# A fused conditional block on eight cores: order of copies and requests in the first half, and a split last tile

**Trace summary.** How to read it: one execution, slowest core, us unless ns; L and a number is a source line. 1 busy time by engine, 2 the same in 40 slices (tenths; PEclk the granted TensorE clock), 3 DMA queues, 4 the chain that set the end, 5 groups by cost and what they waited for, 6 DMA issues and landing times.

```text
span 376.0 us, 6249 instructions; the slowest of 8 cores (371.7 to 376.0 us)
## 1 busy us (share of the span) xinstructions
PE 362.6 (96%) x2110; PEld 244.3 (65%) x2110; DVE 198.0 (53%) x572; ACT 191.4 (51%) x547; POOL 156.8 (42%) x270
## 2 busy tenths in 40 slices
PE   8878799999999999999999999999999999999995
PEld 3347457444544444777777777777777787777773
DVE  5872664445545516677676667677676661002001
ACT  5141576488879745656666565656666661000000
POOL 6797746366755251864461717364460000000000
PEclk9999999999999999999999999999999999999999
DMA  7698928799998051246023150605159693000000
GB/s 136 181 252 211 304 83 226 268 241 337 314 303 304 9 171 55 67 159 190 35 81 146 40 186 2 224 3 183 42 169 285 224 308 136 0 0 28 2 0 28
DMA packets 21913, 55.73 MB, mean 148 GB/s; under 512 B 3225, under 2 KB 12250, under 8 KB 19322
## 3 DMA queue, kind: packets, MB, share of 16 engines
q1 hardware_dynamic: 15818, 35.85, 32.1%
q0 software_dynamic: 5600, 19.43, 15.8%
q10 hardware_dynamic: 464, 0.06, 0.1%
HBM read 54.73 MB, written 0.61 MB: 147 GB/s over the span
## 4 chain that ended last, share of the span: by engine, by line
PE 60%; DVE 1%; issue 0%; ACT 0%
PE bank L927 15%; PE bank L941 15%; PE bank L903 14%; PE bank L912 8%; PE bank L929 4%; PE bank L913 2%; PE bank L883 1%; PE bank L949 1%; PE bank L891 0%; ACT sm_t L1024 0%; DVE sm_t L1101 0%; DVE x L1128 0%; DVE new_v L1081 0%; DVE sm_t L1113 0%; DVE rope L1089 0%
## 5 line engine op out<-in xcount | busy, mean ns | idle before, releaser
L857 PE MATMUL bank<-wqkv,keys 128*128 128x512 f32 x160 | 72.4, 595 | 2.0 <-DVE keys L533 2.0
L1024 ACT ACTIVATE sm_t<-sm_t,nm_t 128x544 f32<-128x544 f32 x64 | 47.8, 748 | 40.2 <-DVE nm_t L1106 39.9
L927 PE MATMUL bank<-pt_t,wqkv 128*128 128x128 f32 x512 | 67.7, 275 | 0.0
L790 POOL COPY keys<-wqkv 128x256 f32 x112 | 43.1, 434 | 56.5 <-issue 56.5
L903 PE MATMUL bank<-keys,q 128*128 128x512 f32 x128 | 66.2, 600 | 0.0
L1032 ACT ACTIVATE pt_t<-bank 128x512 f32<-128x512 f32 x64 | 37.7, 589 | 50.9 <-PE bank L913 50.7
L927 PEld LDWEIGHTS bank<-pt_t,wqkv 128*128 128x128 f32 x512 | 62.2, 192 | 0.8
L941 PE MATMUL bank<-wqkv,q 128*128 128x512 f32 x128 | 55.6, 595 | 0.0
L912 PEld LDWEIGHTS bank<-ident,sm_t 128*128 128x128 f32 x256 | 31.8, 141 | 34.2 <-issue 31.3
L941 PEld LDWEIGHTS bank<-wqkv,q 128*128 128x128 f32 x128 | 39.3, 309 | 15.7 <-DVE q L1119 0.8
L857 PEld LDWEIGHTS bank<-wqkv,keys 128*128 128x128 f32 x160 | 28.7, 190 | 31.5 <-issue 30.8
(11 more groups left out here) (156 smaller groups left out, 469.6 us busy)
## 6 DMA issues: line engine op xcount, KB each, us to landing
wqkv<-in_wqkv SPq DMA_DIRECT2D x12, 1024.0 KB, 15.8
wqkv<-in_k_pages SPq DMA_DIRECT2D x8, 1024.0 KB, 16.2
wqkv<-in_wo SPq DMA_DIRECT2D x8, 1024.0 KB, 12.5
q<-kpad SPq DMA_DIRECT2D x4, 304.0 KB, 6.1
wqkv<-in_wb_t SPq DMA_DIRECT2D x1, 1024.0 KB, 9.1
wqkv<-kpad SPq DMA_DIRECT2D x3, 304.0 KB, 9.1
wqkv<-kpad SPq DMA_DIRECT2D x1, 576.0 KB, 9.2
keys<-in_xr SPq DMA_DIRECT2D x1, 512.0 KB, 5.2
```

The lines of the kernel that those rows point to most:

```text
L790: last = pool.tensor_copy(stage[:, b % K_RING, i:i + 1], cache[:, bass.ds(page, 1)])
L857: last = pe.matmul(pJ[u % len(pJ)].rearrange("p g d -> p (g d)"), x[:, c], weights[:, n % W_RING, c], start=(c == 0), stop=(c == LC - 1))
L927: pe.matmul(out, vg[:, b % 2, c, D * g:D * (g + 1)], pt[:, j, P * c:P * (c + 1)], start=(c == 0), stop=False)
L1024: act.activation(sm[:, i % 3], sm[:, i % 3], ACT.Exp, bias=nm[:, i % 3:i % 3 + 1], scale=SCALE, accum_out=den[:, i % 4:i % 4 + 1]).then_in ...
```

**Timings so far.**

| | before |
|---|---|
| median of 3 runs | 379.75 us (377.72 to 444.16) |
| the profiled execution's own time | 378.14 us |
| its span, slowest core | 376.0 us (the eight cores: 371.7 to 376.0) |
| PE busy | 362.6 us (96%) |
| DVE, ACT, POOL busy | 198.0, 191.4, 156.8 us |
| DMA rate in the slices 56.4 to 65.8, 65.8 to 75.2, 75.2 to 84.6 us | 226, 268, 241 GB/s |
| DMA engines busy in these slices | 0.8, 0.7, 0.9 |

**Task.**

```python
x = x + ssm_convolution(x)           # kernel K (32 x 512) from log_dt, A, C; causal convolution, + x*D, cut at a length
x = x + x @ base_weight.T + base_bias + (x @ A[id].T) @ B[id].T
x = x + paged_attention(x)           # Wq, Wk, Wv, RMS norm with q_norm_w and k_norm_w, rope,
                                     # softmax over 512 cached keys and 32 new ones, Wo
x = x + einsum('bct,bcd->bdt', x, weights[condition])
...
def _rmsnorm(t, w):
    var = jnp.mean(t * t, axis=-1, keepdims=True)
    return t * jax.lax.rsqrt(var + EPS) * w
```

**Change tried.** Six moves. VectorE leaves the first linear layer's sums (`leave_x2(0, 0)`, `leave_x2(0, 1)`) ahead of the copies of tiles 4 and 5. The norm weights come as one row, and TensorE spreads them over the partitions by a product with a row of ones; ScalarE scales them on the way out of PSUM. ScalarE leaves `a_t` after the copies of tiles 0 and 1. Toeplitz tile 7 is requested behind weight block 2 instead of ahead of it. `keyno` and `same` are requested behind weight block 6 in the main phase's loop (`W_RING + 2`) instead of ahead of the loop. The last output tile passes the mixing step and is stored as two halves of 256 columns (`PIECES`).

```diff
 KEYS = NPP * PSIZE
 KC = KEYS // P
 STEPS = B * HK
+PIECES = (0, 0, L), (1, 0, L // 2), (1, L // 2, L)
 EPS = 1e-6
 SCALE = float(D) ** -0.5
 NEG = -1e30
...
     lags, at = scratch(late, at, NL)
     warm, at = scratch(late, at, 1)
     norm_w, at = scratch(late, at, 2, D)
+    one_row, at = scratch(late, at, P)
+    norm_row, at = scratch(late, at, 2 * D)
+    one_row, norm_row = one_row[0:1], norm_row[0:1]
     thr, at = scratch(late, at, 1)
     half_pi, at = scratch(late, at, 1)
     keep, at = scratch(late, at, P)
...
     pc = [bank[2][:, 0:3 * P], bank[3][:, 0:P], bank[6][:]]
     p_x1t = [bank[4][:, 0:3 * P], bank[5][:, 0:P], bank[1][:]]
     conv_out = [pc[i][:, P * (g - lo):P * (g - lo + 1)] for i, (lo, hi) in enumerate(CONV_PARTS) for g in range(lo, hi)]
+    p_norm = bank[1][:, 0:2 * D]
     p_at, p_h = bank[6], [bank[7][:, 0:P], bank[6][:, 0:P]]
     pz = [bank[o // 2][:, P * (o % 2):P * (o % 2 + 1)] for o in range(LC)]
...
     at_turned, at_ready, h_done, h_masked = sem("at_turned"), sem("at_ready"), sem("h_done"), sem("h_masked")
     z_done, bias_in = sem("z_done"), sem("bias_in")
     k_link, pool_link = sem("k_link"), sem("pool_link")
-    parts_ready = sem("parts_ready")
+    parts_ready, one_set, norm_spread, norm_left = sem("parts_ready"), sem("one_set"), sem("norm_spread"), sem("norm_left")
     rope_angle, rope_trig = sem("rope_angle"), sem("rope_trig")
     rows_in_dram = lambda g: HP if g in WHOLE else QP
...
         sp.dma_start(consts, io["consts"]).then_inc(consts_in, 16)
         sp.dma_start(ints[:], io["ints"]).then_inc(ids_in, 16)
         sp.dma_start(seq[:], seq_src).then_inc(seq_in, 16)
+        sp.dma_start(norm_row, io["norm_w"].rearrange("k d -> (k d)").unsqueeze(0)).then_inc(norm_in, 16)
         sp.dma_start(xr_in_order, io["xr"].rearrange("p (h c b) -> p h c b", h=S, c=LC)).then_inc(xr_in, 16)
         sp.dma_start(m.ident[:], io["ident"]).then_inc(ident_in, 16)
         sp.dma_start(skip[0:2 * LA], io["skip"].rearrange("p (f u n) -> p f u n", f=2, u=2)).then_inc(skip_in, 16)
...
             sp.dma_start(m.wqkv[:, n * LC * L:(n + 1) * LC * L], io["wqkv"][W_ORDER[n]]).then_inc(m.w_in[n], 16)
         load_w(0)
-        sp.dma_start(norm_w, io["norm_w"].unsqueeze(0).broadcast_to([P, 2, D])).then_inc(norm_in, 16)
         for g in range(NG // 2, TILES - 1):
             load_toep(sp, g)
         load_w(1)
-        for g in range(TILES - 1, NG):
-            load_toep(sp, g)
+        load_toep(sp, TILES - 1)
         load_w(2)
+        load_toep(sp, TILES)
         sp.wait_ge(conv_done, NG // 2)
         load_w(3)
...
         ints_of = lambda name: ints_f[:, INT_AT[name]]
         pool.memset(zeros, 0.0).then_inc(zeros_set, 1)
         pool.memset(half_pi, HALF_PI).then_inc(half_pi_set, 1)
+        pool.memset(one_row, 1.0).then_inc(one_set, 1)
         pool.memset(xr[:, :, 0:LC - 1], 0.0).then_inc(xr_ready, 1)
...
         link(copy(m.mix_idx[:], cond))
         link(copy(m.lens[:], ints_of("seq_len")))
-        pool.wait_ge(norm_in, 16)
-        link(ts(norm_w, norm_w, float(D) ** 0.5, None, ALU.mult))
+        pool.wait_ge(norm_left, 1)
         pool.wait_ge(rope_trig, 1)
         h = D // 2
         sin, cos, sin_neg = rope_t[:, 0], rope_t[:, 1], rope_r[:, 0]
...
         waves(1)
         copy = lambda o, i: act.activation(o, i, ACT.Copy)
         store_kernels(act, 1, 1)
+        act.wait_ge(norm_spread, 1)
+        act.activation(norm_w.rearrange("p k d -> p (k d)"), p_norm, ACT.Copy, scale=float(D) ** 0.5).then_inc(norm_left, 1)
+        for g in range(2):
+            spread_kernels(act, copy, g)
         act.wait_ge(at_turned, 1)
         act.activation(a_t.rearrange("p c n -> p (c n)"), p_at[:], ACT.Copy).then_inc(at_ready, 1)
-        for g in range(2):
-            spread_kernels(act, copy, g)
         leave_x1t(act, copy, 0)
         leave_x1t(act, copy, 1)
         act.wait_ge(rope_angle, 1)
...
         mask_h(0)
         dve.wait_ge(bias_in, 16)
         for i in range(2):
-            spread_half(dve, 4 + i)
             leave_x2(0, i)
-        for g in range(6, NG):
+        for g in range(4, NG):
             spread_half(dve, g)
         def second_half(step):
...
                                          w[rows, f, k, hs].rearrange("p h a -> p (h a)"),
                                          trig[rows, f, k, hs, LA:], start=(k == 0), stop=(k == 1))
             last.then_inc(k_ready, 1)
+        pe.wait_ge(one_set, 1)
+        pe.wait_ge(norm_in, 16)
+        pe.wait_ge(krow_ready, 2)
+        pe.matmul(p_norm, one_row, norm_row, start=True, stop=True).then_inc(norm_spread, 1)
         pe.wait_ge(ident_in, 16)
         pe.wait_ge(rows_in, 32)
         for c in range(LC):
...
         def linear(k):
             pe.wait_ge(wb_ready, LC)
+            if k == 0:
+                pe.wait_ge(norm_left, 1)
             for o in range(LC):
                 for c in range(LC):
                     pe.matmul(pz[o], wb[:, c, P * o:P * (o + 1)], x1t[:, k, c].rearrange("p b q -> p (b q)"),
...
     pX = [bank[i] for i in (5, 7)]
     p_rows = [bank[i] for i in (0, 1)]
     table = [nc.gpsimd.alloc_register(f"page{i}") for i in range(NPP)]
-    pW, pM = [bank[i] for i in (6, 0)], [bank[i] for i in (3, 2)]
+    pW, pM = [bank[i] for i in (6, 0)], [bank[i] for i in (3, 2, 4)]
     x2v_ready, proj_done, rotated, summed, squared, rstd_step, rstd_ready = (sem(n) for n in (
         "x2v_ready", "proj_done", "rotated", "summed", "squared", "rstd_step", "rstd_ready"))
...
             sp.dma_start(cache[:, n * i:n * (i + 1)],
                          io["k_pages"][n * i * D:n * (i + 1) * D].rearrange("(j d) n -> d j n", d=D)).then_inc(cache_in, 16)
-        sp.dma_start(m.keyno[:], io["keyno"].broadcast_to([P, KEYS])).then_inc(m.keyno_in, 16)
-        sp.dma_start(m.same[:], io["same"].rearrange("p (b s) -> p b s", b=TB)).then_inc(m.same_in, 16)
         sp.dma_start(m.pages[:], io["ints"][0:1, INT_AT["pages"]]).then_inc(m.pages_in, 16)
         sp.wait_ge(m.conv_done, NG)
         free_early = LATE - W_RING
...
             if n == W_RING:
                 sp.wait_ge(m.x2t_ready, 2 * NT)
                 sp.wait_ge(m.tables_ready, 1)
+            if n == W_RING + 2:
+                sp.dma_start(m.keyno[:], io["keyno"].broadcast_to([P, KEYS])).then_inc(m.keyno_in, 16)
+                sp.dma_start(m.same[:], io["same"].rearrange("p (b s) -> p b s", b=TB)).then_inc(m.same_in, 16)
             if free_early + n - W_RING < KC_PIECES:
                 load_pages(free_early + n - W_RING)
...
             if g == WO_EARLY:
                 sp.wait_ge(v_in[(B - 1) % 2], 16 * KC * (B // 2))
             sp.dma_start(wo[:, REP * g:REP * (g + 1)], io["wo"][:, REP * g:REP * (g + 1)]).then_inc(wo_in[g], 16)
-        for t in range(NT):
-            sp.wait_ge(out_ready, t + 1)
-            sp.dma_start(io["out"][t], m.x2[:, t]).then_inc(stored, 16)
-        sp.wait_ge(stored, 16 * NT)
+        for n, (t, lo, hi) in enumerate(PIECES):
+            sp.wait_ge(out_ready, n + 1)
+            sp.dma_start(io["out"][t][:, lo:hi], m.x2[:, t, lo:hi]).then_inc(stored, 16)
+        sp.wait_ge(stored, 16 * len(PIECES))
     def gpsimd(pool):
         def gather(out, name, idx, done):
...
                                  start=(h == 0), stop=(h == HQ - 1))
             last.then_inc(wo_done, 1)
-        def mix(t):
+        def mix(n):
+            t, lo, hi = PIECES[n]
             pe.wait_ge(diag_ready, t + 1)
-            pe.wait_ge(added, t + 1)
+            pe.wait_ge(added, n + 1)
             pe.wait_ge(pt_ready, STEPS)
-            pe.matmul(pM[t][:], diag[:, t].rearrange("p b s -> p (b s)"), m.x2[:, t],
+            pe.matmul(pM[n][:, 0:hi - lo], diag[:, t].rearrange("p b s -> p (b s)"), m.x2[:, t, lo:hi],
                       start=True, stop=True).then_inc(mixed, 1)
         for u in range(NU):
...
         mix(0)
         project_out(1)
         mix(1)
+        mix(2)
     def scalar(act):
         def squares(r):
...
             dve.tensor_copy(q[:, g:g + GH, b].rearrange("p g s h -> p g (s h)"),
                             pO[half % 2][:].rearrange("p (g n) -> p g n", g=GH)).then_inc(ot_ready, 1)
-        def add_out(t):
+        def add_out(n):
+            t, lo, hi = PIECES[n]
             dve.wait_ge(wo_done, t + 1)
-            dve.tensor_tensor(m.x2[:, t], pW[t][:], m.x2[:, t], ALU.add).then_inc(added, 1)
-
-        def add_mix(t):
-            dve.wait_ge(mixed, t + 1)
-            dve.tensor_tensor(m.x2[:, t], pM[t][:], m.x2[:, t], ALU.add).then_inc(out_ready, 1)
+            x = m.x2[:, t, lo:hi]
+            dve.tensor_tensor(x, pW[t][:, lo:hi], x, ALU.add).then_inc(added, 1)
+
+        def add_mix(n):
+            t, lo, hi = PIECES[n]
+            dve.wait_ge(mixed, n + 1)
+            x = m.x2[:, t, lo:hi]
+            dve.tensor_tensor(x, pM[n][:, 0:hi - lo], x, ALU.add).then_inc(out_ready, 1)
         for r in range(NR):
             rotate(r)
...
```

(2 more changed lines are left out.)

**Outcome.** Slower: a run takes 5.0% more time than it did.

| | before | after |
|---|---|---|
| median | 379.33 us (4 runs, 377.72 to 444.16) | 397.98 us (4 runs, 397.02 to 398.32) |
| ratio, with its 95% interval | | 1.0502 [1.046, 1.0545] |
| span of the profiled execution, slowest core | 376.0 us (core 0) | 395.1 us (core 4) |
| TensorE busy | 362.6 us (96%) | 364.9 us (92%) |

The kernel became 5% slower. TensorE's work hardly changed (2.3 us more busy time), so the 19.1 us of span are time in which it stood still, or ran at a lower clock.

A forecast was written before the change was run, and what follows sets the result against it. TensorE was taken as the bound, busy 96% of the span from 39.6 us to the end. 378.5 us plus 12 for the stall less 1 for the gains gave 389.5 us, range 383 to 396.

The forecast's parts named there:

- this chain: GpSimd waits for `same` to build diagonals after root(4), root(5) stands behind it, and turn(5) behind root(5): some 12 us of stall.
- The stall would be 12 us: Before turn(5) on TensorE: turn(5) at 93 to 94 us instead of 81, a stall nothing later takes up.
- The 4 us: On GpSimd after `same` lands: the diagonals, a root (1.04 us and its addition) and four norms of 0.41, about 4 us.
- The landing: `same`, requested at 77.2 us behind some 5.3 MB at about 255 GB/s, lands at about 90 us, 13 us after its request.
- the prediction's other way out: In the transfer queue: `same`, only 64 KB, overtakes the blocks, lands near 80 us, stall about 4 us, time about 380 us.
- Nothing else would follow from the stall: After turn(5): the sum adds 12 us for the stall and no further loss behind it.
- Leaving the first linear layer's sums first: Before unit 0: TensorE idles 2.0 us until VectorE has left the sums; leaving them first gives most of that back.
- the prediction's caveat: Before unit 0: the gain may be lost, as tile 7 lands behind 1 MB of weights and VectorE's first rotation follows its copy.
- The split end: At the end: half of the last 0.69 us addition, and half of the steps beside it, go, about 0.7 us.

**Why the direction was forecast rightly, and the size was not.**

The main cause: `same`, 64 KB that only the mixing step, from 362 us on, needs, is requested some 48 us later than before, into the busiest stretch of the transfer queue, while GpSimd's program still waits for it between two steps of the running chain of norms, root(4) and root(5) (root(r) is GpSimd's step for the norm of unit r, turn(r) the step of TensorE that needs it). GpSimd stood still for 19.5 us, and TensorE, whose next step was turn(5), for 16.8. With the two requests of the key numbers and of `same` alone put back, the kernel took 1.0026 [0.9999, 1.0053] of the time before; with these two requests alone moved in the kernel before, 1.0531 [1.0405, 1.0657]; and with them moved there but GpSimd's wait moved as well, from r = 4 to r = 16 of its loop, 1.0073 [1.0038, 1.0108]. The transfer's lateness is thus nearly harmless, and the wait's place in an engine's program makes it a stall.

The prediction named this chain and forecast a slower kernel, 389.5 us with a range to 396; the kernel took 397.98. The steps one by one:

- *The stall would be 12 us, because `same` would land at about 90 us and turn(5) follow some 4 us later.* The 4 us were right (95.4 to 99.2 us). The landing was the mis-sized term, and the main error: it came at 95.4 us. Unit 6, whose end frees the request, was done 1.3 us later than assumed, and from there to the landing it took 16.8 us, where 13 were forecast. In bytes: the rate was right (255 GB/s assumed, 260 measured from the request of weight block 4 at 70.7 us to 95.4 us), but 6.4 MB moved in that time instead of 5.3. The forecast left out the 0.26 MB of the key numbers, which go ahead of `same`; some 0.8 MB more were other transfers of the same stretch, which it did not count.

  The request itself was made at 83.3 us and not at 77.2, since SyncE's issue of the weight block and of the key numbers ahead of it took 1.84 and 2.79 us (key numbers 0.60 before). That the 12.1 us from request to landing lie near the 13 forecast is therefore a coincidence. Nor is the slow issue the main part of the error: on four other cores of the same execution these issues took 0.34 to 0.93 us, and `same` landed 13.7 to 15.9 us after the request of block 6, against 15.3 to 16.8 us on the four cores with slow issues, in the mean 1.4 us more. As far as these cores show, most of what SyncE lost in issuing, the transfer did not have to wait again afterwards.

  The Trainium skill, in "DMA: Bandwidth & Descriptors", section "Queues, rings and completion order", says that each transfer engine takes the descriptors of a ring in order. The trace agrees: 64 KB behind megabytes took 12.1 us, and the prediction's other way out, in which they overtake the weights and land near 80 us, did not come.
- *Nothing else would follow from the stall.* Left out was the clock. The granted clock was 0.50 from 90 to 100 us, in which TensorE stood still until 99.2, and the turn and the projection behind the pause took 1.11 and 4.81 us instead of 0.66 and 3.60: 1.6 us from turn(5) to turn(6). The Trainium skill, in "TensorE: Matmul & The Clock Gate", section "HAM oscillation — how this bites in real kernels", tells of waits behind which the next work starts at the low clock; the trace agrees, with these numbers.
- *Leaving the first linear layer's sums first would give most of 2.0 us back before the first projection (unit 0), if tile 7 did not take it again; the sum counted 1 us for this and the end together.* This term was wrong in sign. The 2.02 us were read on the slowest core; on five of the eight cores of the kernel before, unit 0 waited for nothing, on the others 0.4, 1.2 and 2.0 us. And VectorE's copies of Toeplitz tiles 4 and 5, put back behind the sums, made their convolutions wait 1.1 to 1.3 us: from unit 0 to the first turn, turn(0), it took 14.7 to 15.7 us before, and 16.1 to 16.3 once requests and tile 7 were early again. Tile 7 behind a weight block took its part as well, as the prediction's caveat had it: in the changed kernel turn(0) waited 2.4 us on the slowest core, 2.2 and 0.5 on two others and nothing on the other five. Together turn(0) was 1.3 us later than before on the slowest core, not earlier. With requests and tile 7 early, the kernel that keeps the rest of the change took 0.9994 [0.9969, 1.002] of the time before, so no gain clear of noise is left; the interval has room for about 1 us either way.
- *The split end would win about 0.7 us.* It did, in the trace: 0.5 us from turn(5) to the last addition once the 1.6 us of low clock are taken out, and 0.2 us of the store.

The sum as it came: 1.3 for the late turn(0), 16.9 for the pause, 1.6 for the clock, less 0.7 at the end, 19.1 us in the span. Forecast were 12 less 1. Not settled is how much of the 0.7% that remained with GpSimd's wait out of the way belongs to which of the two requests; in the profile of that kernel one core waited 3.7 us for a weight block, another 1.3 us, and no run parted the 256 KB of key numbers from the 64 KB of `same`.

**What to carry to other kernels.**

Before a transfer is requested later, look up where in each engine's program the wait for it stands, and not where its data are needed: an engine that works in order makes everything behind the wait late, here the norms of all later units. If a request moves back, move its wait behind the urgent work too. A wait read on the slowest core is worth a look on the others before it is counted as a gain, and a step put first is paid for by the step that it displaces.

**What the runs showed of the hardware.**

SyncE's own issue of a transfer was not a fixed small cost. The same kind of request took 0.35 us at 70.7 us and 1.84 and 5.48 us (blocks 6 and 7, at 78.56 and 84.98 us) when several megabytes were under way, so that requests behind it came late before they had to queue. It differed between the cores of one execution: four of them issued block 6 in 0.34 us, and block 7, some 4 us later, in 5.16 to 7.05. The landing moved by less than the request did. And a pause of TensorE cost more than its length: 16.8 us of standing still brought 1.6 us of work at the low clock after it.
